# Means and window bases read from PSUM, and another order of the last group, in a graph layer on one core

### What is the reference?

```python
def _layernorm(x, axis=-1, eps=1e-05):
    m = jnp.mean(x, axis=axis, keepdims=True)
    v = jnp.var(x, axis=axis, keepdims=True)
    return (x - m) / jnp.sqrt(v + eps)
...
h = jnp.maximum(_layernorm(x, axis=-1), 0.0)
cat = jnp.concatenate((h[src], h[dst], edge_attr_128), axis=-1)
msg = jax.nn.relu(cat @ W1 + b1)
aggr = jax.ops.segment_sum(msg, dst, num_segments=x.shape[0])
g = aggr + h
out = x + (gamma * (g - mean(g)) * jax.lax.rsqrt(var(g) + 1e-05) + beta)
```

### What was edited?

Before the subtraction of the mean in the first stage, a new step `place_mean` copies the seven means of a chunk into unused PSUM columns, and `centre` reads them from there; the window bases that are subtracted from `dst_f` are read from a PSUM copy too. The first load of row numbers covers two groups of four gathers where it covered one. The message of the last group is added and rectified in two parts, three quarters and then the last one. The steps that finish the last three blocks stand in another order: the last two blocks go through each step side by side, with one square root and one reciprocal for both, and the last block is stored by ACT.

```diff
@@ -35,6 +35,7 @@
 GROUP = P * SUB
 UNROLL = 4
 WIN = 64
+FIRST = 2
 LEAD = 128
 X_LEAD = 4
 EARLY = 6
@@ -188,6 +189,9 @@
 
         ps_count, ps_zero = ps_hot[0][:, 0:WIN], ps_hot[0][:, WIN:WIN + 1]
         ps_part = ps_hot[0][0:WIN, 2 * WIN:2 * WIN + 1]
+
+        ps_bases = ps_hot[1][:, 0:ID_ROWS]
+        ps_mean = [ps_turn[par][1][:, (CHUNK - 4) * P:(CHUNK - 4) * P + CHUNK] for par in range(2)]
 
         ps_first = ps_hot
         ps_base, ps_bad = ps_edge[0], ps_edge[1][0:1, 0:1]
...
@@ -452,11 +458,10 @@
                 round_(ROUNDS - 2)
                 for u in range(LEFT):
                     step(ROUNDS - 1, u)
-                for b in range(ROUNDS - 4, BLOCKS):
-                    rows = P if b < BLOCKS - 1 else LAST_ROWS
+                for b in range(ROUNDS - 4, BLOCKS - 1):
                     sp.wait_ge(s_out, b + 1)
-                    sp.dma_start(out[b * P:b * P + rows, :], out_rows[0:rows, int(b == BLOCKS - 1), :]
-                                 ).then_inc(s_out_stored, 16)
+                    rows = out_rows if b < BLOCKS - 2 else total
+                    sp.dma_start(out[b * P:(b + 1) * P, :], rows[:, 0, :]).then_inc(s_out_stored, 16)
                 sp.wait_ge(s_b_stored, (ROUNDS - 1) * 16)
                 sp.wait_ge(s_out_stored, BLOCKS * 16)
             with sp.Else():
@@ -503,9 +508,10 @@
 
             pool.wait_ge(s_first_picks, 16)
             pool.sem_inc(s_gate_pool, 1)
-            gather_early(0)
+            for s in range(FIRST):
+                gather_early(s)
             pool.wait_ge(s_early_picks, 16)
-            for s in range(1, EARLY_GROUPS):
+            for s in range(FIRST, EARLY_GROUPS):
                 gather_early(s)
 
             pool.wait_ge(s_planned, 1)
@@ -738,7 +744,13 @@
                 with pe.Fori(EARLY_ROWS + 1, ROUNDS - 1) as i:
                     round_(i)
                 round_(ROUNDS - 1, LEFT)
-                sums(ROUNDS - 1, LEFT - 1)
+                pe.wait_ge(s_hot, GROUPS)
+                pe.wait_ge(s_added, GROUPS - 2)
+                for k in range(SUB):
+                    pe.wait_ge(s_last_msg, 1 if k < SUB - 1 else 2)
+                    mm = pe.matmul(ps_sums[(LEFT - 1) % 2], msg[:, (LEFT - 1) % 2, k, :], onehot[:, LEFT - 1, k, 0:WIN],
+                                   start=(k == 0), stop=(k == SUB - 1))
+                mm.then_inc(s_sum, 1)
                 turn_total(BLOCKS - 2)
                 turn_total(BLOCKS - 1, 1)
             with pe.Else():
@@ -775,8 +787,8 @@
         def _(act):
             early_src = src[0:EARLY_GROUPS * EARLY * UNROLL * GROUP].rearrange(
                 "(s g p k) -> p s g k", s=EARLY_GROUPS, g=EARLY * UNROLL, p=P)[:, :, EARLY * UNROLL - 1, :]
-            act.dma_start(early_picks[:, 0, :], early_src[:, 0, :]).then_inc(s_first_picks, 16)
-            act.dma_start(early_picks[:, 1:, :], early_src[:, 1:, :]).then_inc(s_early_picks, 16)
+            act.dma_start(early_picks[:, 0:FIRST, :], early_src[:, 0:FIRST, :]).then_inc(s_first_picks, 16)
+            act.dma_start(early_picks[:, FIRST:, :], early_src[:, FIRST:, :]).then_inc(s_early_picks, 16)
             act.wait_ge(s_const, 6)
 
             def deviate_chunk(c):
@@ -929,7 +941,8 @@
                             early_columns(i)
                         if u == 1 and early_before:
                             keep_early(i - 1)
-                        relu(i, u)
+                        if not (last and u == groups - 1):
+                            relu(i, u)
                         if u == 1 and early:
                             early_deviation(i)
                         if u == 2 and early_before:
@@ -952,15 +965,25 @@
                 round_(EARLY_ROWS, early_before=True)
                 with act.Fori(EARLY_ROWS + 1, ROUNDS - 1) as i:
                     round_(i)
+                def last_relu(part, first, end):
+                    to = msg[:, (LEFT - 1) % 2, first:end, :]
+                    act.wait_ge(s_last_z, part)
+                    act.activation(to, to, ACT.Relu).then_inc(s_last_msg, 1)
+
                 round_(ROUNDS - 1, LEFT)
+                last_relu(1, 0, SUB - 1)
+                h_once_more(BLOCKS - 1, 1)
+                last_relu(2, SUB - 1, SUB)
                 deviate(ROUNDS - 3)
                 h_once_more(BLOCKS - 2)
-                h_once_more(BLOCKS - 1, 1)
                 act.wait_ge(s_added, GROUPS)
                 stage(BLOCKS - 2)
                 stage(BLOCKS - 1, 1)
-                deviate(BLOCKS - 2)
-                deviate(BLOCKS - 1, 1)
+                act.wait_ge(s_o_moments, BLOCKS)
+                act.wait_ge(s_o_scale, BLOCKS - 2)
+                act.activation(o_dev[:, :], o_moments[:, :, 1], ACT.Sqrt, bias=eps[:, 0:1]).then_inc(s_o_dev, 2)
+                act.wait_ge(s_out, BLOCKS)
+                act.dma_start(out[(BLOCKS - 1) * P:N, :], out_rows[0:LAST_ROWS, 1, :]).then_inc(s_out_stored, 16)
             with act.Else():
                 h_ahead(0)
                 store_b(0)
@@ -1006,6 +1029,14 @@
                 dve.tensor_tensor(pair_sum[:, :, :], halves[:, :, 1:3], halves[:, :, 4:6], ALU.add)
                 dve.tensor_tensor(pair_gap[:, :], halves[:, :, 1], halves[:, :, 4], ALU.subtract).then_inc(s_vec, 1)
 
+            def place_mean(c, par):
+
+                dve.wait_ge(s_vec, c * 3 + 3)
+                if past(c, 2):
+                    dve.wait_ge(s_h_cols, c - 1)
+                dve.sem_inc(s_gate_dve, 1)
+                dve.tensor_copy(ps_mean[par], mean_all[:, bass.ds(first_block(c), CHUNK)]).then_inc(s_mean, 1)
+
             def centre(c, par):
 
 
@@ -1017,8 +1048,9 @@
                                          in1=gap_sq[:, :], op0=ALU.mult, op1=ALU.add).then_inc(s_var, 1)
                 if past(c, 2):
                     dve.wait_ge(s_turned, c - 1)
+                dve.wait_ge(s_mean, c + 1)
                 dve.tensor_tensor(centred[:, par, :, :], x_all[:, blocks, :],
-                                  mean_all[:, blocks].unsqueeze(2).to_broadcast([P, CHUNK, H]), ALU.subtract
+                                  ps_mean[par].unsqueeze(2).to_broadcast([P, CHUNK, H]), ALU.subtract
                                   ).then_inc(s_centred, 1)
 
             def scale(c):
@@ -1038,6 +1070,7 @@
 
             def step(c, par, half):
 
+                place_mean(c + 1, 1 - par)
                 moments(c + 2, par, half)
                 centre(c + 1, 1 - par)
                 sums(c + 2)
...
@@ -1152,7 +1187,7 @@
                     dve.wait_ge(s_out, b)
                 dve.tensor_tensor(x_beta[:, place, :], x_block(b), beta_all[:, :], ALU.add).then_inc(s_x_beta, 1)
 
-            def add_h(b, place=0):
+            def sum_up(b, place=0):
 
                 dve.wait_ge(s_fin_turned, b + 1)
                 dve.wait_ge(s_h_again, b + 1)
@@ -1161,28 +1196,45 @@
                     dve.wait_ge(s_out, b)
                 dve.tensor_tensor(total[:, place, :], ps_total[place], h_again[:, place, :], ALU.add
                                   ).then_inc(s_total, 1)
+
+            def halves_of(b, place=0):
                 dve.wait_ge(s_total, b + 1)
                 dve.bn_stats(o_halves[:, place, :], total[:, place, :]).then_inc(s_o_halves, 1)
+
+            def moments_of(b, place=0):
                 dve.wait_ge(s_o_halves, b + 1)
                 dve.sem_inc(s_gate_dve, 1)
                 dve.bn_aggr(o_moments[:, place, :], o_halves[:, place, :]).then_inc(s_o_moments, 1)
+
+            def times_gamma(b, place=0):
                 dve.wait_ge(s_o_moments, b + 1)
                 dve.scalar_tensor_tensor(out=scaled[:, place, :], in0=total[:, place, :],
                                          scalar=o_moments[:, place, 0:1], in1=gamma_all[:, :],
                                          op0=ALU.subtract, op1=ALU.mult).then_inc(s_scaled, 1)
 
+            def add_h(b, place=0):
+                sum_up(b, place)
+                halves_of(b, place)
+                moments_of(b, place)
+                times_gamma(b, place)
+
+            def last_step(b, place=0, to=None):
+                if to is None:
+                    to = out_rows[:, place, :]
+                    if place == 0 and past(b, 1):
+                        dve.wait_ge(s_out_stored, b * 16)
+                dve.wait_ge(s_scaled, b + 1)
+                dve.wait_ge(s_x_beta, b + 1)
+                dve.scalar_tensor_tensor(out=to, in0=scaled[:, place, :],
+                                         scalar=o_scale[:, place:place + 1], in1=x_beta[:, place, :],
+                                         op0=ALU.mult, op1=ALU.add).then_inc(s_out, 1)
+
             def finish(b, place=0):
 
                 dve.wait_ge(s_o_dev, b + 1)
                 dve.reciprocal(o_scale[:, place:place + 1], o_dev[:, place:place + 1]).then_inc(s_o_scale, 1)
-                if place == 0 and past(b, 1):
-                    dve.wait_ge(s_out_stored, b * 16)
```

(59 more changed lines are left out.)

### What does the profiler show before the change?

One profiled execution on the slowest core, in us unless ns is written; L12 is line 12 of the kernel. 1 busy time (PEld: TensorE's weight loads), 2 busy tenths in 40 slices (PEclk: granted clock), 3 DMA queues, 4 the chain that ended last, 5 costly groups with the idle time before them and its releaser, 6 DMA issues.

```text
span 1978.7 us, 50794 instructions
## 1 busy us (share of the span) xinstructions
PE 1574.5 (80%) x11881; PEld 1499.0 (76%) x11881; DVE 1263.3 (64%) x3422; ACT 644.1 (33%) x1506; POOL 1486.1 (75%) x1575
## 2 busy tenths in 40 slices
PE   5678888878878887888888788888777887877776
PEld 4578777777878777787877778878777787877776
DVE  7556666666666666766666676666566565656555
ACT  5423333323333332323333333333223232333223
POOL 7777777777777777777777777777777777777775
PEclk9888988889888887989888798888999889899988
DMA  9644545555465555545555554555555555555453
GB/s 257 194 143 135 172 141 162 154 148 167 135 169 146 157 157 145 168 133 169 148 156 157 144 168 137 166 156 156 153 143 153 150 149 153 157 147 150 146 157 87
DMA packets 244449, 305.83 MB, mean 155 GB/s; under 512 B 50892, under 2 KB 143540, under 8 KB 244420
## 3 DMA queue, kind: packets, MB, share of 16 engines
q1 hardware_dynamic: 168596, 192.06, 31.4%
q0 software_dynamic: 50048, 102.60, 21.3%
q10 hardware_dynamic: 25776, 10.86, 1.9%
HBM read 281.68 MB, written 23.64 MB: 154 GB/s over the span
## 4 chain that ended last, share of the span: by engine, by line
POOL 30%; issue 25%; DMA 15%; PE 14%; DVEq 7%; DVE 6%; POOLq 1%; ACT 1%; ACTq 0%
POOL a_rows L523 27%; DMA a_rows<-table_a,picks 15%; PE ps_pre L677 4%; DVEq L1225 4%; PE ps_pre L678 4%; POOL aggr L499 3%; PE ps_edge L664 2%; DVE onehot_cols L1203 2%; DVE msg L1221 1%; PE ps_sum L689 1%; PE ps_fin L689 1%; PE ps_sum L696 1%; DVE e_norm L1253 1%; DVEq L1218 1%; POOLq L530 0%
## 5 line engine op out<-in xcount | busy, mean ns | idle before, releaser
L523 POOL DMA_INDIRECT a_rows<-table_a,picks x1500 | 1417.2, 945 | 457.1 <-issue 417.5
L677 PE MATMUL ps_pre<-w_c,edge_cols 128*128 128x128 f32 x3128 | 684.1, 305 | 57.9 <-issue 57.4
L678 PE MATMUL ps_pre<-b_win,onehot_cols 128*128 128x128 f32 x3128 | 673.9, 301 | 0.0
L897 ACT ACTIVATE msg<-msg 128x512 f32<-128x512 f32 x391 | 246.3, 630 | 1167.4 <-DVE msg L1221 1145.7
L677 PEld LDWEIGHTS ps_pre<-w_c,edge_cols 128*128 128x128 f32 x3128 | 546.8, 219 | 73.2 <-issue 72.8
L1221 DVE TENSOR_TENSOR msg<-ps_pre,a_rows 128x512 f32<-128x512 f32 x391 | 269.9, 690 | 490.1 <-DMA a_rows<-table_a,picks 363.0
L678 PEld LDWEIGHTS ps_pre<-b_win,onehot_cols 128*128 128x128 f32 x3128 | 545.1, 218 | 0.0
L1203 DVE SCALAR_TENSOR_TENSOR onehot_cols<-space,base_all,ps_hot 64x512 f32<-64x512 int32 x391 | 437.6, 1119 | 0.0
L664 PE MATMUL ps_edge<-ident,edges 128*128 128x128 f32 x1564 | 265.3, 297 | 5.5 <-DMA edges<-in_edge_attr 5.5
L893 ACT ACTIVATE edge_cols<-ps_edge 128x512 f32<-128x512 f32 x391 | 227.3, 581 | 112.2 <-PE ps_edge L664 104.9
L689 PE MATMUL ps_sum<-onehot,msg 128*128 128x64 f32 x1568 | 217.2, 285 | 51.6 <-issue 40.2
(11 more groups left out here) (122 smaller groups left out, 1036.1 us busy)
## 6 DMA issues: line engine op xcount, KB each, us to landing
edges<-in_edge_attr SPq DMA_DIRECT2D x391, 256.0 KB
space<-in_dst SPq DMA_DIRECT2D x391, 128.0 KB
a_rows<-table_a,picks POOLq DMA_INDIRECT x1500
b_win<-table_b SPq DMA_DIRECT2D x391, 32.0 KB
out<-out_rows SPq DMA_DIRECT2D x97, 64.0 KB
table_b<-b_rows ACTq DMA_DIRECT2D x96, 64.0 KB
x_all<-in_x SPq DMA_DIRECT2D x13, 448.0 KB
table_a<-a_out SPq DMA_DIRECT2D x13, 448.0 KB, 3.9
```

Of the source, the lines that this page charges most:

```text
L523: pool.indirect_dma_start(a_rows[:, u, k, :], None, table_a[:, :], bass.IndirectOffsetOnAxis(ap=picks[:, u, k:k + 1], axis=0),).then_inc(s ...
L677: pe.matmul(to, edge_cols[:, u % 2, k * P:(k + 1) * P], w_c[:, :], start=True, stop=False)
L678: mm = pe.matmul(to, onehot_cols[:, u % 2, k * P:(k + 1) * P], b_win[:, u, :], start=False, stop=True)
L897: act.activation(msg[:, u % 2, :, :], msg[:, u % 2, :, :], ACT.Relu).then_inc(s_msg, 1)
```

### What were the times without the change?

| | us |
|---|---|
| time, median of 3 runs (1980.12 to 1983.15) | 1980.97 |
| the profiled execution's own time | 1980.51 |
| its span in the profile | 1978.7 |
| busy: PE, DVE, ACT, POOL | 1574.5, 1263.3, 644.1, 1486.1 |
| first and last gather of the early rows (L499) start | 4.56, 90.07 |
| first and last gather of the table's rows (L523) start | 91.32, 1964.42 |

### Did it help?

Change in run time: -0.48%.

The changed kernel takes 1971.32 us, the median of six runs (1970.68 to 1973.75), where the kernel before took 1980.58 us beside it (1980.09 to 1983.15). The ratio is 0.9952 with a 95% interval of 0.994 to 0.9965: faster by 9.3 us. The profile after is of the longest of the six executions, 1973.75 us with a span of 1971.9 us, so it shows 6.8 of those 9.3 us.

A forecast was written before the change was run, and what follows sets the result against it. The prediction took POOL's gathers to pace the kernel nearly throughout. From 1980.97 us it took 6.5 for the early gathers and 2.4 for the tail, added 0.1 for the wider load: 1972.2 us, between 1970.2 and 1974.8.

The forecast's parts named there:

- What bounds the kernel: Main loop: POOL's 1,500 gathers, 945 ns each and about 0.30 us before each, set the pace; an earlier start moves all that follows.
- The early gathers: First stage: 64 gathers at 1051 ns against 945, an excess of 6.8 us; PSUM means and bases save 6.5 us.
- The copies on DVE: First stage: 14 small copies fall off the chain, since tables are stored by 73.92, over 10 us before POOL needs them.
- the feared delay of 1.75 us per chunk: First stage: copy waits for ACT to empty its PSUM bank, 14 chunks lengthen, 1985.7 us; slower by over 0.2% given 0.02.
- The wider first load of row numbers: Start of the kernel: brings nothing, since idle time there is nearly all issue gap, and may cost 0.1 us.
- The tail: After the last gather: last quarter alone saves about 1.5 us, last two blocks side by side about 0.9 us.

### Why was the prediction right, and where a term of it missed?

The main cause of the measured outcome: POOL's indirect gathers pace the kernel from the start nearly to the end, and DVE subtractions with both operands in SBUF had held up the early ones. With the means and the window bases read from PSUM and nothing else changed, the kernel took 1972.91 us against 1980.28 us beside it, 7.4 of the 9.3 us, and its trace shows 6.7 us of that ahead of the main loop. With all copies and waits of the change left in place and only the means read from SBUF again, it went back to 1977.05 us, and the 64 early gathers from 952 to 1057 ns each.

- What bounds the kernel: I took the gathers' pace, 945 ns and 0.30 us between them, as the bound of the whole main loop, so that an earlier start would be kept to the end. That held. In the kernel with the PSUM operands alone the main loop began 6.69 us earlier and was 1872.86 us long, against 1873.10 us.
- The early gathers: I read from their mean of 1051 ns against 945 an excess of 6.8 us, and forecast 6.5 us of it gone. In the traces 6.3 us went, with the first gather and one other still stretched. The cause was right: a gather that started during a subtraction ended 0.81 to 0.85 us after it did, both before (with one exception, below) and when the means were put back into SBUF, and with the means in PSUM 13 gathers started during a subtraction and took 0.94 or 0.95 us. Of the excess of before, 5.7 us fell on 10 gathers beside the 14 subtractions of means and 1.0 us on one beside the subtraction of the window bases. Its size depends on where the gathers' starts fall: with only the means put back it was 7.1 us on 12 gathers. The Trainium skill, page "SBUF — State Buffer", section "Who interferes with whom", states that a VectorE instruction with two inputs in SBUF contends with a GpSimd instruction that reads SBUF, and that one with at most one SBUF input, outside the 2-port perf modes, does not; with this the traces agree (1.90 us against 0.94). The same section says that a probe had shown `tensor_tensor` not to stall a DMA issued by GpSimd, and infers that descriptor generation needs the write interface, where `tensor_tensor` takes only the read interface. For an indirect gather the measurement here decides otherwise: 1.90 us instead of 0.94 when it starts 0.03 us behind the subtraction.
- The copies on DVE: I held them to be off the chain. They were: the tables were stored by 72.27 us against 73.92 us before, and the feared delay of 1.75 us per chunk didn't come.
- The wider first load of row numbers: this is the term that was mis-sized. I gave it at most 0.1 us, and in the traces it costs 1.0 us: it lands 3.9 us after its issue where the load for one group lands after 2.9 us, and the first gather starts at 5.59 us instead of 4.56 us. I had looked only at what the wider load could save, a wait that wasn't there, and not at the wait of 2.21 us for that very load that stood before the first gather. Since POOL paces everything behind it, the microsecond goes through to the end: with the load for one group again the changed kernel took 1969.91 us, 10.4 us less than the kernel before beside it, where the whole change had gained 9.3 us.
- The tail: I forecast 1.5 us from adding and rectifying only a last quarter after the last gather, and 0.9 us from the last two blocks side by side. The traces show 6.60 - 4.83 = 1.8 us up to the last sum and 4.46 - 3.49 = 1.0 us from there to the last output row. The new order alone took 1977.41 us against 1980.28 us, 2.9 us where 2.4 were forecast. The two halves of the tail were not run apart, so their split rests on the traces.

The PSUM operands and the tail as run, -7.4 and -2.9 us, and the wider load as its traces show it, +1.0 us, sum to -9.3 us, and -9.3 us was measured. That they meet to a tenth is luck in part, as the intervals of the two ratios reach 2.6 and 1.9 us to either side. I had forecast -6.5, -2.4 and +0.1, or -8.8 us. The first two were 0.9 and 0.5 us too small and the third 0.9 us too small the other way, so the misses partly cancelled and the sum was only 0.5 us too little; that it came so close was luck and not the size of its terms. The other 0.4 us by which the forecast of 1972.2 us lies above the 1971.32 us is the kernel before, which stood at 1980.97 us when I forecast and at 1980.58 us over all six of its runs. Open is why the profiled execution of the changed kernel was 2.4 us above its median; its main loop, with gathers of 946 ns in the mean, is 1.35 us longer than in the trace before and 2.15 us longer than in that of the same kernel with the load for one group (1874.45 against 1872.30 us).

### What carries over to other kernels?

Where one engine issues without a pause from start to end, compare the mean duration of its instructions stage by stage: a longer mean in one stage, times the count, is time that can be had, and the timeline names the neighbour that overlaps the long ones. A small operand that is broadcast, such as a mean or a base, can be copied into unused PSUM columns, here for 0.17 us, so that the large DVE operation reads only one operand from SBUF and POOL's gathers go on beside it. And a load that the pacing engine waits for at the very start should carry only what its first instruction needs, even where the later ones would like more.

### What did the runs show of the hardware that I had not expected?

The load of row numbers for the first group, 128 partitions with 16 bytes each, landed 2.9 us after its issue, and for two groups, 128 partitions with two pieces of 16 bytes each, after 3.9 us. Twice the number of small pieces, and 4 KB in place of 2, cost a whole microsecond; the second load behind it also came later, after 10.4 us against 8.0 us, which no gather waited for in these two traces. Other transfers were under way at the same time, and a load alone was not measured.

Whether a subtraction with both operands in SBUF lengthens a gather is decided at the gather's start. A gather 0.12 us or more under way when the subtraction starts isn't lengthened anywhere in the three traces whose subtractions of means read both from SBUF, and in each of them one is just 0.12 us under way. One that is 0.03 or 0.04 us under way, or that starts up to 0.92 us behind the subtraction's start, ends 0.81 to 0.86 us after the subtraction does, so it is lengthened by anything from 1.03 down to 0.07 us:

```profile
49.53 1.97 POOL L500 DMA_INDIRECT aggr<-in_x,early_picks  x1 [0.30 <-issue]
49.57 1.08 DVE L1038 TENSOR_TENSOR space<-x_all,mean_all 128x896 f32 x1
```

This is from the kernel with only the tail changed. The subtraction takes 1.08 or 1.09 us in all these cases. There is one exception, in the trace before, where both start within 0.01 us of each other:

```profile
43.99 1.13 DVE L1020 TENSOR_TENSOR space<-x_all,mean_all 128x896 f32 x1
44.00 0.94 POOL L499 DMA_INDIRECT aggr<-in_x,early_picks  x1 [0.30 <-issue]
```

Here the gather isn't lengthened, and the subtraction is the longest of its 14.
